# A Mamba block and a ternary feed-forward block: a third of the weight rounding by compares, the norm's rounding on GpSimd, tile places per chunk

### What is the reference?

```python
xn = _layernorm(x)
x = x + attn(xn) + ffn(xn)
# attn: a Mamba block, d_inner 2048, 16 states, convolution of 3 taps
xc, res = split(xn @ W_in.T + b_in);  u = silu(conv(xc) + conv_b)
dlt, B, C = split(u @ W_x.T);  delta = softplus(dlt @ W_dt.T + b_dt)
h = exp(delta * A) * h + delta * B * u      # restarts every 256 tokens
y = sum_n(h * C);  out = (y * silu(res)) @ W_out.T + b_out
# ffn: inner width 4096, all three products are bitlinear
def _weight_quant(w):
    scale = 1.0 / clip(mean(abs(w)), 1e-05)
    return clip(round(w * scale), -1.0, 1.0) / scale
def _act_quant(x):
    scale = 127.0 / clip(max(abs(x), axis=-1), 1e-05)
    return clip(round(x * scale), -128.0, 127.0) / scale
bitlinear = lambda x, w: _act_quant(x) @ _weight_quant(w).T
out = bitlinear(silu(bitlinear(xn, w_gate)) * bitlinear(xn, w_up), w_down)
```

### Which lines change?

- Every third piece of weights (`j % 3 == 1`) is rounded in another way: GpSimd writes whether 2w is above the mean (1 or 0) to a small bf16 buffer `big`, and VectorE computes (w < -mean/2) - `big` in one instruction and writes fp8. The result is minus the rounded weight, so ScalarE's sign is negated too, as are the scales of the products.
- The rounding of the normed activations to fp16 (`xq16`) goes from ScalarE to GpSimd.
- The tables of places are given chunk by chunk, with most entries as before and some moved by one to four steps. The first norm tile of chunk 2 comes one step earlier, that of chunk 3 two. The seventh feed-forward group starts one step earlier, the eighth four steps later.
- The ring `hCall` of products h*C has three buffers in place of five.

```diff
     LAG = 3
-    XO = [-25, -22, -18, -14, -10, -6, -2, 1, 7, 9, 14, 18, 23, 25, 31, 33]
-    RO = [-24, -20, -16, -12, -8, -4, 1, 5, 8, 12, 16, 20, 24, 27, 33, 37]
-    SO = [-17, -9, -1, 7, 15, 23, 31, 39]
-    GS = [113, 165, 217, 269, 321, 373, 430, 482]
...
-    DO = [41, 42, 43, 44, 45, 46, 47, 48, 49, 50, 51, 52, 54, 55, 56, 57]
-    OO = [15, 15, 16, 16, 19, 19, 20, 20, 23, 24, 25, 25, 28, 28, 29, 29]
-    OL = [3, 3, 4, 4, 7, 7, 8, 8, 10, 10, 14, 14, 17, 18, 19, 19]
-    LO = [2, 19]
+    XO = [[-25, -22, -18, -14, -10, -6, -2, 1, 7, 9, 14, 18, 23, 25, 31, 35], [-25, -22, -18, -14, -10, -6, -2, 1, 7, 10, 14, 18, 23, 25, 29, 33], [-25, -22, -18, -14, -10, -6, -2, 1, 7, 9, 14, 18, 23, 25, 31, 33], [-25, -22, -18, -14, -10, -6, 0, 1, 7, 9, 14, 18, 23, 25, 31, 33], [-25, -22, -18, -14, -10, -6, -2, 1, 7, 9, 14, 18, 23, 25, 29, 33], [-25, -22, -18, -15, -10, -6, -2, 1, 7, 9, 14, 16, 23, 25, 31, 33]]
+    RO = [[-24, -20, -16, -12, -8, -4, 2, 4, 8, 12, 15, 22, 24, 27, 33, 37], [-24, -20, -17, -12, -8, -4, 1, 5, 8, 12, 15, 21, 24, 27, 33, 37], [-24, -20, -16, -12, -8, -4, 1, 5, 8, 12, 15, 20, 24, 27, 33, 37], [-24, -20, -16, -12, -8, -4, 1, 5, 8, 12, 15, 20, 24, 27, 33, 37], [-24, -20, -16, -12, -8, -4, 1, 5, 8, 12, 15, 20, 24, 27, 33, 37], [-24, -20, -16, -12, -8, -4, 3, 6, 9, 13, 16, 22, 25, 28, 34, 38]]
+    SO = [[-17, -9, 1, 7, 15, 23, 31, 39], [-17, -9, -1, 7, 15, 23, 31, 39], [-17, -9, -1, 7, 19, 23, 31, 39], [-17, -5, -1, 7, 15, 23, 31, 39], [-17, -9, -1, 7, 15, 23, 31, 39], [-16, -7, -1, 7, 16, 23, 31, 41]]
+    GS = [113, 165, 217, 269, 321, 373, 429, 486]
...
+    DO = [[41, 42, 43, 44, 45, 46, 47, 48, 49, 50, 51, 52, 54, 55, 56, 57], [41, 42, 42, 43, 44, 45, 46, 47, 48, 49, 50, 51, 53, 53, 54, 55], [41, 42, 43, 44, 45, 46, 47, 48, 49, 50, 51, 52, 54, 55, 56, 57], [41, 42, 43, 44, 45, 46, 47, 48, 49, 50, 51, 52, 54, 55, 56, 57], [41, 42, 43, 44, 45, 46, 47, 48, 49, 50, 51, 52, 54, 55, 56, 57], [41, 42, 43, 44, 45, 46, 47, 48, 49, 50, 51, 52, 54, 57, 58, 59], [41, 42, 43, 44, 45, 46, 47, 48, 49, 50, 51, 52, 54, 55, 56, 57], [41, 42, 43, 44, 45, 46, 47, 48, 49, 50, 50, 53, 53, 54, 55, 56]]
+    OO = [[15, 15, 16, 16, 19, 19, 20, 20, 23, 24, 25, 25, 28, 29, 29, 30], [15, 15, 16, 16, 19, 19, 20, 20, 23, 24, 25, 25, 28, 28, 29, 29], [15, 15, 16, 16, 19, 19, 20, 20, 23, 25, 25, 25, 28, 28, 29, 29], [15, 15, 17, 17, 20, 20, 21, 21, 24, 25, 26, 26, 28, 28, 29, 29], [15, 15, 16, 16, 19, 19, 20, 20, 23, 23, 25, 25, 28, 28, 29, 29], [15, 15, 16, 16, 20, 20, 21, 21, 24, 24, 26, 26, 29, 29, 30, 30], [15, 15, 16, 16, 19, 19, 20, 20, 23, 24, 25, 25, 28, 28, 29, 29], [3, 4, 5, 5, 7, 7, 8, 8, 10, 10, 14, 14, 17, 18, 19, 19]]
+    LO = [[1, 19], [0, 19], [2, 19], [2, 19], [2, 19], [2, 19]]
     AHEAD = 2
-    RDA, RH, RHC, RD, RT = 6, 3, 5, 2, 2
+    RDA, RH, RHC, RD, RT = 6, 3, 3, 2, 2
...
+    big = [salloc(mstk, "big%d" % i, [128, 1024], BF16) for i in range(2)]
...
+    def by_sign(j):
+
+        return j % 3 == 1
...
-        return ac_sign, j + 1
+        return (ve_sign if by_sign(j) else ac_sign), len([i for i in range(j + 1) if by_sign(i) == by_sign(j)])
...
-                if at_ln(k, 5) is not None:
-                    i = at_ln(k, 5)
-                    s.wait_ge(ve_sx, i + 1)
-                    if i >= 1:
-                        s.wait_ge(pe_tile, tile_no["lt", (i - 1, 1)] + 1)
-                    s.activation(xq16[:], xt[i % 2][:], AF.Identity, bias=csts[:, 3:4],
-                                 scale=lst[i % 2][:, 20:21]).then_inc(ac_xq, 1)
                 for kind, j in piece_at.get(k - 1, []):
-                    if kind != "q":
+                    if kind != "q" or by_sign(j):
                         continue
                     if j == 0:
                         s.wait_ge(wo_out[0], 16 * 16)
...
                         s.wait_ge(wq_out[j % 4], 16 * (j // 4))
                     s.wait_ge(po_prep, j + 1)
                     s.activation(wp8[j % 4].bitcast(FP8), wpf[buf_of[kind, j]], AF.Sign, bias=csts[:, 2:3],
-                                 scale=1.0, saturate=False).then_inc(ac_sign, 1)
+                                 scale=-1.0, saturate=False).then_inc(ac_sign, 1)
...
-            v.memset(csts[:, 2:3], -M32).then_inc(ev_cst, 1)
+            v.memset(csts[:, 2:3], M32).then_inc(ev_cst, 1)
...
+                    v.tensor_scalar_mul(swrow[0:1, 108:111], swrow[0:1, 102:105], -1.0).then_inc(ve_sw, 1)
+                    v.tensor_scalar_mul(swrow[0:1, 111:114], swrow[0:1, 102:105], -0.5).then_inc(ve_sw, 1)
...
+                for kind, j in piece_at.get(k - 1, []):
+                    if kind == "q" and by_sign(j):
+                        half = wsrc(j)[0] + 9
+                        v.wait_ge(po_prep, j + 1)
+                        if j >= 4:
+                            v.wait_ge(wq_out[j % 4], 16 * (j // 4))
+                        v.scalar_tensor_tensor(wp8[j % 4].bitcast(FP8), wpf[buf_of[kind, j]], swbc[:, half:half + 1],
+                                               big[j // 3 % 2][:], ALU.is_lt, ALU.subtract,
+                                               saturate=False).then_inc(ve_sign, 1)
...
         @block.gpsimd
         def _(g_):
             for k in STEPS:
+                if at_ln(k, 5) is not None:
+                    i = at_ln(k, 5)
+                    g_.wait_ge(ve_sx, i + 1)
+                    if i >= 1:
+                        g_.wait_ge(pe_tile, tile_no["lt", (i - 1, 1)] + 1)
+                    g_.tensor_scalar(xq16[:], xt[i % 2][:], lst[i % 2][:, 20:21], M16, ALU.mult,
+                                     ALU.add).then_inc(po_xq, 1)
                 if at_ln(k, 4) is not None:
                     i = at_ln(k, 4)
                     g_.wait_ge(ac_xn, i + 1)
...
                         g_.wait_ge(*landed((kind, j)))
                         if j == 0:
                             g_.wait_ge(*evicted(("ws", 2)))
-                        g_.tensor_scalar(w, w, swbc[:, 3 + mat:4 + mat], M32, ALU.mult, ALU.add).then_inc(po_prep, 1)
+                        if by_sign(j):
+                            if j >= 7:
+                                g_.wait_ge(*used((kind, j - 6)))
+                            g_.tensor_scalar(big[j // 3 % 2][:], w, 2.0, swbc[:, mat:mat + 1], ALU.mult,
+                                             ALU.is_gt).then_inc(po_prep, 1)
+                        else:
+                            g_.tensor_scalar(w, w, swbc[:, 3 + mat:4 + mat], M32, ALU.mult,
+                                             ALU.add).then_inc(po_prep, 1)
                 if 0 <= k < NSLOT:
                     u = k // 64 * 4 + k % 4
                     g_.wait_ge(ve_scan, 2 * k + 2)
```

More of the change, by code:

```diff
@@ L114, in build_program @@
     LAG = 3
-    XO = [-25, -22, -18, -14, -10, -6, -2, 1, 7, 9, 14, 18, 23, 25, 31, 33]
-    RO = [-24, -20, -16, -12, -8, -4, 1, 5, 8, 12, 16, 20, 24, 27, 33, 37]
-    SO = [-17, -9, -1, 7, 15, 23, 31, 39]
-    GS = [113, 165, 217, 269, 321, 373, 430, 482]
-    GO = [0, 4, 8, 12, 16, 20, 24, 28]
-    TO = [35, 36, 37, 38, 40, 41, 42, 43]
-    DO = [41, 42, 43, 44, 45, 46, 47, 48, 49, 50, 51, 52, 54, 55, 56, 57]
-    OO = [15, 15, 16, 16, 19, 19, 20, 20, 23, 24, 25, 25, 28, 28, 29, 29]
-    OL = [3, 3, 4, 4, 7, 7, 8, 8, 10, 10, 14, 14, 17, 18, 19, 19]
@@ new lines, in build_program @@
+    SO = [[-17, -9, 1, 7, 15, 23, 31, 39], [-17, -9, -1, 7, 15, 23, 31, 39], [-17, -9, -1, 7, 19, 23, 31, 39], [-17, -5, -1, 7, 15, 23, 31, 39], [-17, -9, -1, 7, 15, 23, 31, 39], [-16, -7, -1, 7, 16, 23, 31, 41]]
+    GS = [113, 165, 217, 269, 321, 373, 429, 486]
+    GO = [[0, 4, 8, 12, 16, 20, 24, 28], [0, 4, 8, 12, 16, 20, 24, 28], [0, 4, 8, 12, 16, 20, 24, 28], [0, 4, 8, 12, 16, 20, 24, 28], [0, 4, 8, 12, 16, 20, 24, 28], [0, 4, 8, 12, 16, 20, 24, 28], [0, 4, 8, 12, 16, 20, 24, 28], [0, 4, 8, 12, 16, 20, 24, 28]]
@@ new lines, in build_program @@
+    TO = [[35, 36, 37, 38, 40, 41, 42, 43], [35, 36, 37, 38, 40, 41, 42, 43], [35, 36, 37, 38, 40, 41, 42, 43], [35, 36, 37, 38, 40, 41, 42, 43], [35, 36, 37, 38, 40, 41, 42, 43], [35, 36, 37, 38, 40, 41, 42, 43], [35, 36, 37, 38, 40, 41, 42, 43], [35, 36, 37, 38, 40, 41, 42, 44]]
+    DO = [[41, 42, 43, 44, 45, 46, 47, 48, 49, 50, 51, 52, 54, 55, 56, 57], [41, 42, 42, 43, 44, 45, 46, 47, 48, 49, 50, 51, 53, 53, 54, 55], [41, 42, 43, 44, 45, 46, 47, 48, 49, 50, 51, 52, 54, 55, 56, 57], [41, 42, 43, 44, 45, 46, 47, 48, 49, 50, 51, 52, 54, 55, 56, 57], [41, 42, 43, 44, 45, 46, 47, 48, 49, 50, 51, 52, 54, 55, 56, 57], [41, 42, 43, 44, 45, 46, 47, 48, 49, 50, 51, 52, 54, 57, 58, 59], [41, 42, 43, 44, 45, 46, 47, 48, 49, 50, 51, 52, 54, 55, 56, 57], [41, 42, 43, 44, 45, 46, 47, 48, 49, 50, 50, 53, 53, 54, 55, 56]]
@@ L167, in build_program @@
     acc = salloc(mstk, "acc", [128, 96], F32)
-    swrow = salloc(mstk, "swrow", [1, 112], F32)
-    swbc = salloc(mstk, "swbc", [128, 6], F32)
+    swrow = salloc(mstk, "swrow", [1, 116], F32)
+    swbc = salloc(mstk, "swbc", [128, 12], F32)
```

(37 more changed lines are left out.)

### What did one profiled run look like?

One profiled execution on the slowest core, in us unless ns is written; L12 is line 12 of the kernel. 1 busy time (PEld: TensorE's weight loads), 2 busy tenths in 40 slices (PEclk: granted clock), 3 DMA queues, 4 the chain that ended last, 5 costly groups with the idle time before them and its releaser, 6 DMA issues.

```text
span 2208.6 us, 45940 instructions; the slowest of 8 cores (2188.3 to 2208.6 us)
## 1 busy us (share of the span) xinstructions
PE 1741.4 (79%) x11276; PEld 1073.0 (49%) x11276; DVE 1722.0 (78%) x2183; ACT 1778.8 (81%) x3379; POOL 1482.8 (67%) x884
## 2 busy tenths in 40 slices
PE   4356655655558779988898899799979989988997
PEld 3234443423334455655465556555555556545543
DVE  6469989845556787896699778889878988997980
ACT  4399988877989987897689879888887988986850
POOL 3245667867878776676568756775676778888661
PEclk9678877677778999999999999999999999999999
DMA  9969999699888768434942575356736466338538
GB/s 295 287 193 290 297 290 291 192 298 288 270 244 267 240 236 273 159 129 150 294 155 96 189 265 177 119 184 210 244 119 211 145 224 207 133 112 259 181 108 283
DMA packets 160467, 474.90 MB, mean 215 GB/s; under 512 B 20485, under 2 KB 37141, under 8 KB 160154
## 3 DMA queue, kind: packets, MB, share of 16 engines
q1 hardware_dynamic: 160218, 471.99, 67.0%
HBM read 425.70 MB, written 46.22 MB: 214 GB/s over the span
## 4 chain that ended last, share of the span: by engine, by line
PE 38%; ACT 20%; DMA 16%; issue 12%; DVE 7%; POOL 4%; SPq 3%; ACTq 0%; DVEq 0%; POOLq 0%
PE psD L812 11%; ACT dAb L826 8%; PE psD L703 8%; DMA s_w<-guT 6%; PE psDB L662 4%; DMA wring<-s_win 4%; PE psY L686 4%; DVE hbuf L1023 3%; PE psD L741 3%; PE psD L709 3%; PE psD L749 2%; POOL hCall L1306 2%; ACT guT L1000 2%; DMA wring<-s_w 2%; ACT L826 1%
## 5 line engine op out<-in xcount | busy, mean ns | idle before, releaser
L1306 POOL TENSOR_TENSOR hCall<-hbuf,Cball 128x1024 bf16<-128x1024 bf16 x512 | 1085.5, 2122 | 460.1 <-DVE hbuf L1023 408.1
L1023 DVE TENSOR_TENSOR_SCAN hbuf<-dAb,psDB 128x512 bf16<-128x512 bf16 x1024 | 1207.8, 1205 | 85.2 <-PE psDB L662 72.2
L826 ACT ACTIVATE dAb<-delta_t,alneg 128x255 bf16<-128x255 bf16 x2048 | 871.4, 496 | 2.0 <-DVE hbuf L1023 0.8
L662 PE MATMUL psDB<-diagall,duT 128*128 128x256 bf16 x2048 | 403.5, 290 | 181.6 <-DVE hbuf L1023 164.1
L812 PE MATMUL psD<-wring,xqf 128*128 128x512 fp8e4 x2048 | 493.6, 384 | 27.5 <-ACT duT L890 13.0
L662 PEld LDWEIGHTS psDB<-diagall,duT 128*128 128x128 bf16 x2048 | 193.5, 102 | 325.3 <-issue 235.3
L686 PE MATMUL psY<-hCall,eye 128*128 128x256 bf16 x2048 | 335.8, 290 | 14.7 <-DVE gated L1201 12.1
L812 PEld LDWEIGHTS psD<-wring,xqf 128*128 128x128 bf16 x2048 | 197.0, 99 | 235.2 <-issue 53.0
L703 PE MATMUL psD<-wring,guT 128*128 128x512 fp8e4 x1024 | 244.0, 382 | 21.7 <-DMA wring<-s_w 12.0
L686 PEld LDWEIGHTS psY<-hCall,eye 128*128 128x128 bf16 x2048 | 210.0, 104 | 60.8 <-issue 23.2
L741 PE MATMUL psD<-xnsc,wring 128*128 128x258 bf16 x1024 | 159.0, 307 | 74.2 <-DMA wring<-s_win 43.5
(11 more groups left out here) (130 smaller groups left out, 1908.9 us busy)
## 6 DMA issues: line engine op xcount, KB each, us to landing
wring<-s_w SPq DMA_DIRECT2D x256, 512.0 KB, 6.2
wring<-s_wout SPq DMA_DIRECT2D x128, 512.0 KB, 6.6
wring<-s_win SPq DMA_DIRECT2D x112, 512.0 KB, 6.7
gu<-w_ffn SPq DMA_DIRECT2D x104, 512.0 KB, 10.2
guT<-w_ffn SPq DMA_DIRECT2D x88, 512.0 KB, 7.8
s_w<-guT SPq DMA_DIRECT2D x96, 128.0 KB, 6.4
gu<-w_inh SPq DMA_DIRECT2D x17, 512.0 KB, 14.4
xt<-xh SPq DMA_DIRECT2D x16, 512.0 KB, 7.2
```

Of the source, the lines that this page charges most:

```text
L662: mm = t.matmul(psDB[(2 * n + h) % 3][:].rearrange("p (n t) -> p n t", n=2)[:, :, tb * 128:(tb + 1) * 128], duT[Q // 2 % RT][:, (Q % 2 * 2 ...
L826: s.activation(dAb[n % RDA][:, i * CH + 1:(i + 1) * CH], delta_t[Q // 2 % RD][:, Q % 2 * CH + 1:(Q % 2 + 1) * CH], AF.Exp, bias=0.0, scale ...
L1023: v.tensor_tensor_scan(hbuf[k % RH][:, h * 512:(h + 1) * 512], dAb[k % RDA][:, h * 512:(h + 1) * 512], psDB[(2 * k + h) % 3][:], 0.0, ALU. ...
L1306: g_.tensor_tensor(hC[k % RHC][:], hbuf[k % RH][:], Cbc[u % RUN][:], ALU.mult).then_inc(po_mul, 1)
```

### How fast was the old version?

| | |
|---|---|
| time, median of 3 (lowest to highest) | 2215.2 us (2213.1 to 2217.18) |
| profiled execution: time / span of its slowest core | 2210.77 / 2208.6 us |
| TensorE busy | 1741.4 us, 79% |
| VectorE (DVE) busy | 1722.0 us, 78% |
| ScalarE (ACT) busy | 1778.8 us, 81% |
| GpSimd (POOL) busy | 1482.8 us, 67% |
| chain that ended last | PE 38%, ACT 20%, DMA 16%, issue 12%, DVE 7%, POOL 4% |

### What happened to the run time?

Change in run time: +1.8%.

The changed kernel takes 2253.0 us (median), the kernel before 2216.2 us beside it: a ratio of 1.0178, 95% interval 1.0156 to 1.0199, so 1.8% slower. The two profiled executions took 2253.98 and 2210.77 us, 43 us apart; the medians differ by 37 us. The forecast was 2204 us, with 2225 us as its upper end.

The account below looks back on a forecast made before the run. It took DMA to bound early weight rounding, ScalarE the later part, and TensorE the time after. From 2215 us it took 11 and 4 us and added 4 us for the ring: 2204 us, range 2181 to 2225 us.

Parts of the forecast that it names:

- ScalarE leads in the later part, and 20 signs of 1.14 us taken off it, counted half, give 11 us: Feed-forward weight rounding from 560 us on: 22.8 us off ScalarE, half counted because GpSimd and DMA limit next; 11 us gained.
- GpSimd's share keeps its size: Late weight rounding: GpSimd's work on every third piece stays as large as before, with GpSimd busy 44.47 and 41.74 of 50 us.
- VectorE has room for the compares, 1.47 us each at most: Late weight rounding: 20 compares of 1,024 elements, bounded from 735 ns for 512, add at most 29 us to VectorE.
- In the first, transfer-bound part nothing is gained, and VectorE waits for stores: Early weight rounding, DMA 0.98 busy at 450 us: no gain counted; VectorE now also waits for a store to leave.
- The re-placed tiles and the norm's rounding give 4 us: After weight rounding, TensorE-limited: norm's rounding takes 1.23 us per tile off ScalarE; with re-placed tiles, 4 us gained.
- the smaller ring takes 4 us: Product ring cut from five to three buffers: more GpSimd waits for TensorE's sum, mostly ahead of three steps' slack; 4 us lost.
- The strongest way to the other side: Ring waits of 34.0 us double, half reaching the scan; VectorE's store stops return most of 11 us: near 2226 us; slower 0.22.

### Why was the prediction wrong?

**The main cause.** In the stretch where the weight pieces are rounded (steps 71 to 143 of the list, some 350 us), GpSimd became the engine that sets the pace: the change raised its work there from 284 to 399 us, and the stretch grew from 357 to 403 us. Two things raised it: GpSimd's new compare takes 3.70 us where the multiply-add that it replaces takes 1.12 us, and VectorE's new compare, which reads two tensors in SBUF, holds up GpSimd's instructions. The stretch from the end of step 70 to the end of step 143, and GpSimd's time in instructions in it (overlaps counted once), medians over eight cores, from the traces:

| kernel | stretch, us | GpSimd busy, us |
|---|---|---|
| before | 356.7 | 283.9 |
| all of the change but the compares | 354.3 | 285.6 |
| the change, GpSimd's compare kept, VectorE's left out (ScalarE takes all signs) | 373.3 | 368.0 |
| the change, VectorE's compare replaced by a maximum over one SBUF tensor | 372.0 | 369.0 |
| the change | 403.4 | 399.1 |
| the change, GpSimd's compare operation (is_gt) replaced by an add | 354.1 | 314.0 |
| that, and VectorE's compare replaced by the maximum | 343.9 | 287.1 |

Two terms add up. GpSimd's compare of a 128 x 1024 piece takes 3.70 us, the multiply and add takes 1.12 us: 32 x 2.58 = 83 us, and 285.6 + 83 = 368 us, as measured with the compare alone. VectorE's compare holds up GpSimd's instruction beside it by about 1 us (2.09 in place of 1.12 us), which brings GpSimd to 399 us. With the maximum over one SBUF tensor at the same place, and the same wait for GpSimd before it, GpSimd is at 369 us and the stretch at 372 us, so the hold-ups are the second term, and not VectorE's standing in front of its scans. The maximum is also 1.6 us shorter than the compare, but GpSimd's own time fell with it by the same 30 us as the stretch. Without the compares GpSimd had 69 us of idle time in the stretch; the first term left 5 us of it and lengthened the stretch by 19 us, and all of the second term, 30 us, came on top. In three of the seven kernels GpSimd is at least 98% busy, and the stretch is as long as its work, within 6 us. On the slowest core 41% of the chain of work that ended last, as far as it lies in this stretch, are GpSimd's products by C, compares and multiply-adds; before the change its largest part there, 39%, was the stores of rounded pieces. At the end of the kernel about 37 us of the loss are left (medians 2253.0 and 2216.2 us).

The Trainium skill, "SBUF — State Buffer", section "Who interferes with whom", says that a VectorE instruction with two SBUF inputs contends with a GpSimd instruction that reads SBUF, and that the shared port pair, the only cause of contention, is an exclusive lock. The traces agree in both directions: VectorE's compare took 3.00 us where it began 1.92 us before the end of GpSimd's product, and 1.28 us where GpSimd stood idle; GpSimd's instruction beside it took 2.09 us in place of 1.12 us; and VectorE's maximum over one tensor took 1.22 us beside the same product.

Point by point:

1. "ScalarE leads in the later part, and 20 signs of 1.14 us taken off it, counted half, give 11 us": the gain exists, but only where the work taken off ScalarE costs the other engines little. With an add in place of GpSimd's compare and the maximum over one SBUF tensor in place of VectorE's, the kernel took 0.9928 of the time before (0.9899 to 0.9957), and was 10.0 us ahead at step 143. That the total fits the 11 us is in part luck: steps 112 to 143 gave 14.5 us, and steps 71 to 112, counted at nothing, cost 3 us.
2. "GpSimd's share keeps its size": this is the step that failed. It priced the compare as the instruction that it replaces, by count and not by operation, and it counted collisions with VectorE at nothing. The compare took 3.70 us in place of 1.12 us, the collisions added 30 us, and GpSimd, already 44.47 us of 50 busy, had little room. With an add in place of its compare the time was 0.9979 of that before (0.9935 to 1.0023).
3. "VectorE has room for the compares, 1.47 us each at most": VectorE did have room (37 of 50 us busy after the change), but the bound didn't hold, 2.85 us on average. With GpSimd idle the compare took 1.28 us, inside the bound; what lengthened it was GpSimd's product running beside it, and the instruction that the bound was taken from reads one operand from PSUM. The price was paid in GpSimd's time: with a VectorE instruction of one SBUF tensor at the same place the time was 1.0022 (0.9994 to 1.005) of that before, in place of 1.0178.
4. "In the first, transfer-bound part nothing is gained, and VectorE waits for stores": near. With neither the expensive compare nor the collisions steps 71 to 112 still took 3 us more than before, and VectorE stood 88 us for stores in front of its scans over the whole stretch.
5. "The re-placed tiles and the norm's rounding give 4 us, the smaller ring takes 4 us": not clear of the noise on either count. Without the compares on either engine the rest of the change took 0.9972 of the time before (0.994 to 1.0003), about 6 us less. Five ring buffers instead of three made about 1.5 us of difference by the times and 3.4 us by the traces, which can't tell 4 us from 0 us, though GpSimd's waits for TensorE's sum were 122.9 us with three and 28.5 us with five. Nearly all of these waits cost no time. In the kernel without the compares 7 us of the lead arise between steps 480 and 511, where the eighth group of feed-forward work starts four steps later, and about 5 us are given back behind the last scan (73.3 us from there to the end, 68.5 before).
6. The strongest way to the other side was put at 2226 us, by the ring and by VectorE in front of its scans, waiting for stores. The side was right, but the cause was neither of the two, and the time was 2253 us.

Not separated: what the norm's rounding and the tables of places are each worth, what VectorE's longer compare costs apart from the hold-ups where GpSimd isn't full, and why the compare is slow within GpSimd.

### What carries over to other kernels?

Before work moves to an engine that is 80 to 90% busy in its stretch, price the very operation there, not its neighbour with the same shape: one GpSimd compare cost as much as 3.3 multiply-adds. Count an engine's work in the stretch against the length of the stretch: here, of the 83 us that brought GpSimd up to that length, 19 us came out as time, and of the 31 us beyond it, 30 us. And of a VectorE instruction that is to run beside GpSimd ask how many of its tensors lie in SBUF; with one in PSUM, or only one, nothing collided here (scans at 1.20 us, the maximum at 1.22 us, beside GpSimd's product).

### What did the runs show of the hardware?

- GpSimd's tensor_scalar on 128 x 1024, float32 in and bf16 out, took 3.70 us with (multiply, is_gt) and 1.12 us with (multiply, add).
- VectorE's scalar_tensor_tensor on two SBUF tensors of 128 x 1024 took 1.28 us where GpSimd stood idle and up to 3.27 us where they met; the GpSimd instruction behind it went from 1.12 to 2.09 us. With a GpSimd instruction still running at its start, VectorE's mostly took the rest of that one and about 1.1 us (0.49 us of rest: 1.57 us; 1.91 us: 2.99 us). VectorE's tensor_reduce over one such tensor stayed at 1.22 us, and its scans at 1.20 us.
- With three buffers in place of five in the ring of products, GpSimd's waits for TensorE's sum rose from 28.5 to 122.9 us on the median core, and the time moved by about 1.5 us, inside the noise.
